# A factorised interaction tower on one Trainium2 core: one operand of VectorE's products moves to PSUM, and small memsets stand between its fold additions

## The chip, the cores and the metric

The kernel runs on one core of one Trainium2 chip. The metric is device time in microseconds (us) of one execution; lower is better. Engine names, as the profile has them: PE is TensorE, PEld its weight loads, DVE is VectorE, ACT is ScalarE, POOL is GpSimd, SP is SyncE. PSUM is the accumulation memory of eight banks, which TensorE, VectorE and ScalarE reach; SBUF is the working memory.

## The reference

For 512 samples, 26 embedding rows of 32 numbers are gathered from 26 tables. Two interaction layers follow, and a tower of three dense layers (everything is fp32):

```python
def _cin_layer(x_prev, x0, W, b):
    return jnp.einsum('bik,bjk,hij->bhk', x_prev, x0, W) + b[None, :, None]
x1 = _cin_layer(inputs, inputs, W1, b1)        # 128 outputs
x2 = _cin_layer(x1, inputs, W2, b2)            # 128 outputs
z = jnp.sum(jnp.concatenate([x1, x2], axis=1), axis=-1)

h = jnp.concatenate([z, dense_ctx], axis=1)    # 256 + 16 inputs
h = jnp.maximum(h @ W_top1 + b_top1, 0.0)      # 512
h = jnp.maximum(h @ W_top2 + b_top2, 0.0)      # 256
y = h @ W_top3                                 # 1
```

## The kernel before

The sum over the 32 embedding positions is used to turn both layers into products of fields: for each sample, "triples" hold the sum over positions of (field i x field j) x field l, and W1 and W2 are folded ahead of time into one weight per triple. The 512 samples are four tiles of 128. A tile's 128 partitions are 4 groups of 32 positions; a free axis of 32 slots counts samples inside a group. The fields are split at SPLIT = 14 into a low and a high half. Each half has its own rows of pairs, and they are called LOW and HIGH below.

**GpSimd** (L267 to L279) issues 104 indirect gathers, one per tile and field, into `emb`, which has two buffers. From tile 2 on it waits first until the tile before the last is transposed (`emb_ready`).

**VectorE** runs one list in order. First it sums W1 (L288 to L313) and clears buffers. Then come the fold additions, which add pieces of the folded weights into `fold_t`: 27 at L434, 9 at L445 and 68 at L406 (`hand_over`). Between them lies its work for tile 0. Per tile, that is:
- `place_fields` (L359): wait for the gathers of a part of the fields, transpose the part in 32 x 32 blocks from `emb` to `emb_t` (L364), and copy it to the diagonal blocks of `diag` (`spread_diag`, L235 to L240; one copy for each group, from 32 partitions). The parts are fields 0 to 13, 14 to 22, and 23 to 25, of 448, 288 and 96 elements per partition.
- `multiply_low` (L370): part 0, the 14 products of the LOW pairs (L338), and, from tile 1 on, their diagonal copies.
- `add_dense` (L486): add the dense inputs' share to the first tower layer of the tile before; it waits for that layer on TensorE.
- `multiply_high` (L390): parts 1 and 2, three products of L356 between them, then `diag_ready`, five products of L348 and 13 of L338. The first of the 13 (j = ONE) multiplies by a row of ones.

So `add_dense` of a tile stands between the low and the high half of the next tile. In tile 0, ScalarE makes all low diagonal copies and one of four of the others.

**TensorE** folds the weights (L549), computes the dense inputs' share (L557), transposes `fold_t` in groups of four (L563), and then works tile by tile: `make_triples` for LOW and HIGH (L606, 16 runs of four products over a ring of PSUM banks, `tri_ps`), `make_z` (L618, then L623 and L628), and the tower `layer1` (L648), `layer2` (L666), `layer3` (L676). LOW triples wait for `diag_ready`, HIGH triples for the last product of the tile. In tile 0 the HIGH group's transposes wait for the last fold addition (`added`) and stand between the two halves of the HIGH triples; `make_z` of tile 0 stands behind them. **ScalarE** copies each run of triples out of PSUM (L756) and does the tower's other steps.

PSUM's eight banks are four for `tri_ps` and one each for `z_ps`, `h1_ps`, `h2_ps` and `y_ps`; the last four also serve in turn (`tower_ps`) for the dense share and the groups of transposes.

Of the kernel before, what the change touches and what calls it, by code (L numbers as in the profile page):

```python
# [7 lines left out]
EMB = 32  # L8
# [9 lines left out]
BANKS = 4  # L18
# [54 lines left out]
EARLY, MOST = 4, 12  # L73

# [26 lines left out]
def build(nc, ids, tables, vecs, dense, w1, w2, wt1, wt2, out):  # L101
# [5 lines left out]
    with ctx:  # L107
# [33 lines left out]
        b2x = sb("b2x", [H, 1])  # L141

# [17 lines left out]
        z_ps = ctx.enter_context(nc.psum_tensor("z_ps", [P, 512], fp32))  # L160
        h1_ps = ctx.enter_context(nc.psum_tensor("h1_ps", [P, 512], fp32))
        h2_ps = ctx.enter_context(nc.psum_tensor("h2_ps", [P, 512], fp32))
        y_ps = ctx.enter_context(nc.psum_tensor("y_ps", [P, 512], fp32))
# [27 lines left out]
        emb_ready = sem("emb_ready")  # L191
        diag_ready = sem("diag_ready")
# [16 lines left out]
        z1_ps = h2_ps[:, TOP2:TOP2 + P]  # L209
# [4 lines left out]
        tower_ps = [z_ps, h1_ps, h2_ps, y_ps]  # L214
# [20 lines left out]
        def spread_diag(copy, spread_groups, first, stop):  # L235
# [46 lines left out]
        def _(dve):  # L282
# [47 lines left out]

            def rows_of(at, n):
                return pairs[:, :, at:at + n].rearrange("p s r -> p r s")

            def multiply_pairs(js):
                for j in js:
                    at, i = pairs_with(j)
                    n_i = min(j, FIELDS - 1) + 1 - i
                    last = nc.vector.tensor_tensor(  # L338
                        rows_of(at, n_i), emb_t[:, i:i + n_i, :],
                        emb_t[:, j:j + 1, :].broadcast_to([P, n_i, SLOTS]), ALU.mult)  # L340
                return last

            def multiply_base():

                at = START[HIGH] + SUMMED[HIGH] - pairs_with(0)[0]
                for j in range(BASE):
                    row = at + pairs_with(j)[0]
                    nc.vector.tensor_tensor(rows_of(row, j + 1), emb_t[:, 0:j + 1, :],  # L348
                                            emb_t[:, j:j + 1, :].broadcast_to([P, j + 1, SLOTS]), ALU.mult)

            def multiply_middle():

                at = SUMMED[LOW] + 1 - pairs_with(SPLIT)[0]
                for j in range(SPLIT, MID_STOP):
                    row, n_i = at + pairs_with(j)[0], j + 1 - SPLIT
                    nc.vector.tensor_tensor(rows_of(row, n_i), emb_t[:, SPLIT:j + 1, :],  # L356
                                            emb_t[:, j:j + 1, :].broadcast_to([P, n_i, SLOTS]), ALU.mult)

            def place_fields(n, part, and_diag=True):  # L359

                first, stop = PARTS[part]
                for f in range(first, stop):
                    dve.wait_ge(emb_in[f], 16 * (n + 1))
                nc.vector.transpose(emb_t[:, first:stop, :].rearrange("p f s -> p (f s)"),  # L364
                                    emb[:, n % 2, first * EMB:stop * EMB]).then_inc(emb_ready, 1)
                dve.wait_ge(emb_ready, len(PARTS) * n + part + 1)
                if and_diag:
                    return spread_diag(nc.vector.tensor_copy, range(GROUPS if n else BY_DVE), first, stop)

            def multiply_low(n):  # L370
# [16 lines left out]
                if n:  # L387
                    spread_diag(nc.vector.tensor_copy, range(GROUPS), 0, SPLIT)
# [11 lines left out]
            def hand_over(t, cols, b, rows, source):  # L400
# [4 lines left out]
                dst = fold_t[t][:, cols, at + rows.start - i:at + rows.stop - i]  # L405
                return nc.vector.tensor_tensor(dst, dst, source, ALU.add)  # L406
# [23 lines left out]
            for l in range(SPLIT, MID_STOP):  # L430
                for c2 in range(MID_STOP, FIELDS):
                    at = pairs_with(c2)[0] - START[HIGH]
                    dst = fold_t[HIGH][:, MID_STOP:c2 + 1, at + l - SPLIT]
                    nc.vector.tensor_tensor(dst, dst, fold_t[HIGH][:, l, at + MIDDLE:at + c2 + 1 - SPLIT], ALU.add)  # L434

            for turn in range(2):
# [3 lines left out]
                for l in range(MIDDLE):  # L440
                    for c in range(MIDDLE):
                        if (l > c) == turn:
                            row = pairs_with(SPLIT + max(l, c))[0] - START[HIGH] + min(l, c)
                            dst = fold_t[HIGH][:, MID_STOP:FIELDS, row]
                            last = nc.vector.tensor_tensor(dst, dst, middle[:, l, c, :], ALU.add)  # L445
# [35 lines left out]
            for g, (a, b) in enumerate(HIGH_GROUPS):  # L481
                dve.wait_ge(high_ps, g + 1)
                nc.vector.tensor_copy(fold[0:ROWS[HIGH], HIGH, a:b, :].rearrange("p l h -> p (l h)"),
                                      tower_ps[g][0:ROWS[HIGH], 0:(b - a) * H]).then_inc(high_used, 1)
# [29 lines left out]
        def _(pe):  # L514
            def keep_warm(matmuls):

                for _ in range(matmuls):
                    nc.tensor.matmul(y_ps[:, 0:P], ident[:], ident[:], start=True, stop=True)
# [37 lines left out]
            for m in range(TOP1 // P):  # L556
                nc.tensor.matmul(tower_ps[m][:, 0:(TILES - 1) * P], wt1d_sb[:, m * P:(m + 1) * P],  # L557
# [12 lines left out]
            for g, (a, b) in enumerate(EARLY_GROUPS):  # L570

                pe.wait_ge(dense_used, g + 1)
                transpose_group(tower_ps[g], HIGH, a, b).then_inc(early_ps, 1)
# [293 lines left out]
```

## Time and profile before

| | |
|---|---|
| Time, median of 3 runs | 190.97 us (190.38 to 193.04) |
| The profiled execution's own time | 190.4 us |
| Its span, first to last instruction | 188.6 us |
| PE busy | 155.3 us (82%) |
| DVE busy | 106.7 us (57%), 357 instructions |
| ACT busy | 96.7 us (51%) |
| POOL busy | 118.4 us (63%), 104 gathers of L277 |
| Mean granted TensorE clock | 0.919 of full speed |

Times in the rows are in us from the span's start, means of one instruction in ns. In a timeline a row is a stretch of like instructions: start, length, engine, line, operation, output <- inputs, shape, count, and in brackets the idle time ahead of it and what ended it. TensorE's fp32 matmuls count twice in a row's x. Instructions of one engine overlap at their ends, so the distance between two starts can be shorter than a duration.

### The profile page before, as it was taken

To read this page: it belongs to the slowest core of one execution; us is meant where nothing else is said; L and a number is where in the kernel's file an instruction comes from. 1 tells how busy PE (TensorE), PEld (TensorE's weight loads), DVE (VectorE), ACT (ScalarE), POOL (GpSimd) and SP (SyncE) were. 2 spreads that over 40 slices of the span, in tenths; PEclk is the share of its full clock that TensorE was granted. 3 is DMA by queue.
4 is the path that set the end of the run, shared out by engine and by line. 5 is a ranking of instruction groups with operands and counts; after the bars stand their busy time and mean duration, and the time that the engine had idled before them with its cause. 6 is when DMAs were issued, how large, how long until landed. Compare 5 with 4: busy or idle time off the path is not lost.

```text
span 188.6 us, 3486 instructions
## 1 busy us (share of the span) xinstructions
PE 155.3 (82%) x1274; PEld 149.7 (79%) x1274; DVE 106.7 (57%) x357; ACT 96.7 (51%) x218; POOL 118.4 (63%) x111
## 2 busy tenths in 40 slices
PE   6699995439999993259999961999999529999995
PEld 6599983349999993159999960999999419999983
DVE  1782899599980595588009928940396479200010
ACT  2189989916979011117992111379901206995011
POOL 5877778887887788777777877777788710000000
PEclk9999998556999999958999999589999997999999
DMA  6950000000000000110010001010000000000000
GB/s 144 388 181 16 14 14 7 14 7 16 7 10 14 16 10 10 12 16 12 12 17 14 7 10 16 12 12 14 14 7 8 12 7 0 0 0 2 0 3 0
DMA packets 5342, 5.08 MB, mean 27 GB/s; under 512 B 2353, under 2 KB 4529, under 8 KB 5330
## 3 DMA queue, kind: packets, MB, share of 16 engines
q0 software_dynamic: 3360, 1.72, 6.1%
q1 hardware_dynamic: 1906, 3.15, 4.8%
q8 instruction: 6, 0.10, 0.2%
q10 hardware_dynamic: 64, 0.07, 0.1%
q14 instruction: 6, 0.05, 0.1%
HBM read 4.93 MB, written 0.00 MB: 26 GB/s over the span
## 4 chain that ended last, share of the span: by engine, by line
POOL 61%; issue 17%; PE 16%; DMA 3%; POOLq 1%; DVE 1%; ACT 1%; DVEq 0%
POOL emb L277 61%; PE tri_ps L606 7%; PE z_ps L618 5%; DMA emb<-in_tbl,idx 1%; DMA idx<-in_ids 1%; PE h_ps L648 1%; PE tri_ps L648 1%; POOLq L107 1%; PE h_ps L666 1%; PE tri_ps L666 0%; PE h_ps L628 0%; DVE diag L239 0%; PE y_ps L676 0%; PE h_ps L623 0%; ACT h_sb L793 0%
## 5 line engine op out<-in xcount | busy, mean ns | idle before, releaser
L277 POOL DMA_INDIRECT emb<-in_tbl,idx x104 | 117.0, 1125 | 32.3 <-issue 31.4
L606 PE MATMUL tri_ps<-diag,pairs 128*112 128x108 f32 (+1 forms) x512 | 57.8, 282 | 11.8 <-DVE diag L239 11.8
L606 PEld LDWEIGHTS tri_ps<-diag,pairs 128*112 128x112 f32 (+1 forms) x512 | 57.3, 197 | 12.6 <-issue 12.6
L756 ACT COPY triples<-tri_ps 112x352 f32<-112x352 f32 (+1 forms) x64 | 49.7, 849 | 23.2 <-PE tri_ps L606 23.0
L338 DVE TENSOR_TENSOR pairs<-emb_t 128x384 f32<-128x384 f32 (+13 forms) x108 | 49.6, 615 | 0.1
L618 PE MATMUL z_ps<-triples,fold 106*128 106x128 f32 (+1 forms) x352 | 40.0, 275 | 0.0
L618 PEld LDWEIGHTS z_ps<-triples,fold 106*128 106x128 f32 (+1 forms) x352 | 39.6, 192 | 0.0
L364 DVE STREAM_TRANSPOSE emb_t<-emb 128x448 f32<-128x448 f32 (+2 forms) x12 | 5.6, 466 | 40.9 <-DMA emb<-in_tbl,idx 40.9
L239 DVE COPY diag<-emb_t 32x288 f32<-32x288 f32 (+2 forms) x42 | 16.7, 398 | 0.7
L772 ACT ACTIVATE z_sb<-z_ps,b2x 128x128 f32<-128x128 f32 x4 | 1.5, 368 | 26.4 <-PE z_ps L618 26.4
L505 DVE TENSOR_SCALAR h_sb<-tri_ps,vec_sb 128x128 f32<-128x128 f32 x2 | 0.6, 346 | 21.8 <-PE tri_ps L648 21.8
L666 PE MATMUL h_ps<-h_sb,wt_sb 128*128 128x128 f32 x56 | 7.8, 282 | 6.2 <-ACT h_sb L780 5.8
L549 PE MATMUL tri_ps<-w1s,w_sb 128*128 128x184 f32 x52 | 12.6, 324 | 0.0
L666 PEld LDWEIGHTS h_ps<-h_sb,wt_sb 128*128 128x128 f32 x56 | 6.8, 191 | 7.0 <-ACT h_sb L780 6.3
L549 PE MATMUL tri_ps<-w1c,w_sb 128*128 128x168 f32 x52 | 11.7, 306 | 0.0
L406 DVE TENSOR_TENSOR fold_t<-fold_t,cross 128x84 f32<-128x84 f32 (+23 forms) x50 | 10.8, 299 | 0.0
L765 ACT COPY stacked<-triples 12x512 f32<-12x512 f32 (+1 forms) x16 | 9.0, 563 | 0.3
L549 PEld LDWEIGHTS tri_ps<-w1c,w_sb 128*128 128x128 f32 x52 | 9.0, 190 | 0.0
L549 PEld LDWEIGHTS tri_ps<-w1s,w_sb 128*128 128x128 f32 x52 | 8.4, 191 | 0.0
L742 ACT COPY cross<-tri_ps 128x168 f32<-128x168 f32 x26 | 8.4, 322 | 0.0
L648 PE MATMUL h_ps<-z_sb,wt_sb 128*128 128x128 f32 x56 | 7.2, 277 | 0.0
L648 PEld LDWEIGHTS h_ps<-z_sb,wt_sb 128*128 128x128 f32 x56 | 6.6, 192 | 0.1
(95 smaller groups left out, 125.1 us busy)
## 6 DMA issues: line engine op xcount, KB each, us to landing
emb<-in_tbl,idx POOLq DMA_INDIRECT x104, 2.4
wt_sb<-in_W_top SPq DMA_DIRECT2D x2, 512.0 KB, 8.1
w_sb<-in_L_rec_W SPq DMA_DIRECT2D x1, 768.0 KB, 5.7
w_sb<-in_L_rec_W SPq DMA_DIRECT2D x1, 576.0 KB, 6.7
w_sb<-in_L_rec_W SPq DMA_DIRECT2D x1, 338.0 KB, 4.3
w_sb<-in_L_rec_W SPq DMA_DIRECT2D x1, 320.0 KB, 7.3
idx<-in_ids SPq DMA_DIRECT2D x1, 52.0 KB, 2.3
dense_sb<-in_dense_ctx ACTq DMA_DIRECT2D x1, 32.0 KB, 2.2
```

The costliest lines, as they stand in the source:

```text
L239: last = copy(diag[rows, :, g, first:stop], emb_t[rows, first:stop, :].rearrange("p f s -> p s f"))
L277: nc.gpsimd.indirect_dma_start(out=emb[:, t % 2, col:col + EMB], out_offset=None, in_=tables[f], in_offset=bass.IndirectOffsetOnAxis(ap=id ...
L338: last = nc.vector.tensor_tensor(rows_of(at, n_i), emb_t[:, i:i + n_i, :], emb_t[:, j:j + 1, :].broadcast_to([P, n_i, SLOTS]), ALU.mult)
L406: return nc.vector.tensor_tensor(dst, dst, source, ALU.add)
L549: last = nc.tensor.matmul(tri_ps[:, bank, at:at + weights.shape[1]], w2_sb[:, l, :], weights, start=True, stop=True)
L606: last = nc.tensor.matmul(tri_ps[0:ROWS[t], run % BANKS, q * width:(q + 1) * width], pairs[:, s, START[t]:START[t + 1]], diag[:, s, :, :]. ...
L618: last = nc.tensor.matmul(z_ps[:, 0:P], fold[0:ROWS[t], t, l, :], triples[0:ROWS[t], t, l, :], start=(t == LOW and l == FROM[t]), stop=(t ...
L648: last = nc.tensor.matmul(bank[:, cols], weight, x, start=(part == parts[0] and first), stop=(part == 2), skip_group_check=True)
L666: last = nc.tensor.matmul(bank[:, m * P:(m + 1) * P], wt2_sb[:, c, m * P:(m + 1) * P], h1_sb[:, c, :], start=(c == 0 and (m == 0 or shared ...
L742: nc.scalar.copy(cross[:, l, :, :].rearrange("h c i -> h (c i)"), bank[:, CROSS_AT:BELOW_AT]).then_inc(fold_used, 1)
L756: nc.scalar.copy(dst[:, r * PER_BANK:(r + 1) * PER_BANK, :, :], tri_ps[0:ROWS[t], run % BANKS, 0:PER_BANK * GROUPS * THIRD].rearrange("p ( ...
L765: last = nc.scalar.copy(stacked[QUAD * q:QUAD * q + N_HIGH, 0:m, :], triples[0:N_HIGH, HIGH, q:N_LOW:4, :])
```

## The change

VectorE now makes each transpose twice: first into two banks of PSUM (`emb_ps`, one for the low and one for the high fields), then into `emb_t` as before. The diagonal copies of VectorE read from PSUM; those of ScalarE still read `emb_t`. Of each product's two inputs, the factor that is repeated over the rows (field j) is read from PSUM; the other stays in SBUF. The products by ones become copies from PSUM. Ahead of each of the 104 fold additions stands a memset of one element per partition into `apart`, a buffer that nothing reads.

The two banks are found by putting `z_ps` and `h2_ps` into one bank (`zh_ps`), the other part of z and `y_ps` into another (`zy_ps`), and by giving `tri_ps` three banks in place of four. `tower_ps` has three banks, so the fourth group of a kind waits for the first one's copy.

```diff
-BANKS = 4
+BANKS = 3
+APART = 128
...
+            bank, base = (0, 0) if first < SPLIT else (1, SPLIT)
+            return emb_ps[:, bank, (first - base) * SLOTS:(stop - base) * SLOTS]
...
-                last = copy(diag[rows, :, g, first:stop], emb_t[rows, first:stop, :].rearrange("p f s -> p s f"))
+                last = copy(diag[rows, :, g, first:stop], placed[rows].rearrange("p (f s) -> p s f", s=SLOTS))
...
+            def let_pool_read():
+                at = next(apart_at)
+                nc.vector.memset(apart[:, at:at + 1], 0.0)
+            def factor(j, n):
+                return in_psum(j, j + 1).unsqueeze(1).broadcast_to([P, n, SLOTS])
...
-                    last = nc.vector.tensor_tensor(
-                        rows_of(at, n_i), emb_t[:, i:i + n_i, :],
-                        emb_t[:, j:j + 1, :].broadcast_to([P, n_i, SLOTS]), ALU.mult)
+                    if j == ONE:
+                        last = nc.vector.tensor_copy(
+                            rows_of(at, n_i), in_psum(i, i + n_i).rearrange("p (f s) -> p f s", s=SLOTS))
+                        continue
+                    last = nc.vector.tensor_tensor(rows_of(at, n_i), emb_t[:, i:i + n_i, :], factor(j, n_i), ALU.mult)
...
+                nc.vector.transpose(in_psum(first, stop), emb[:, n % 2, first * EMB:stop * EMB]).then_inc(emb_placed, 1)
                 nc.vector.transpose(emb_t[:, first:stop, :].rearrange("p f s -> p (f s)"),
                                     emb[:, n % 2, first * EMB:stop * EMB]).then_inc(emb_ready, 1)
+                dve.wait_ge(emb_placed, len(PARTS) * n + part + 1)
...
                 dst = fold_t[t][:, cols, at + rows.start - i:at + rows.stop - i]
+                let_pool_read()
                 return nc.vector.tensor_tensor(dst, dst, source, ALU.add)
...
             for g, (a, b) in enumerate(HIGH_GROUPS):
-                transpose_group(tower_ps[g], HIGH, a, b).then_inc(high_ps, 1)
+                if g >= len(tower_ps):
+                    pe.wait_ge(high_used, g - len(tower_ps) + 1)
+                transpose_group(tower_ps[g % len(tower_ps)], HIGH, a, b).then_inc(high_ps, 1)
```

Two places of VectorE's list show what moves. The first is tile 0, where part 1 of the fields is placed between fold additions. Before (L364 the transpose, L239 the diagonal copies, L356 the products of the first high fields, L406 the additions):

```order
L364 STREAM_TRANSPOSE emb_t<-emb 128x288
L239 COPY diag<-emb_t 32x32x9 x3
L356 TENSOR_TENSOR pairs<-emb_t 128x32
L356 TENSOR_TENSOR pairs<-emb_t 128x2x32
L356 TENSOR_TENSOR pairs<-emb_t 128x3x32
L406 TENSOR_TENSOR fold_t<-fold_t,cross 128x12
L406 TENSOR_TENSOR fold_t<-fold_t,cross 128x12x2
L406 TENSOR_TENSOR fold_t<-fold_t,cross 128x12x3
```

The same place in VectorE's list of the changed kernel (its own line numbers: L386 and L387 the two transposes, L249 the copies, L378 the products, L346 the memsets, L432 the additions):

```order
L386 STREAM_TRANSPOSE emb_ps<-emb 128x288
L387 STREAM_TRANSPOSE emb_t<-emb 128x288
L249 COPY diag<-emb_ps 32x32x9 x3
L378 TENSOR_TENSOR pairs<-emb_t,emb_ps 128x32
L378 TENSOR_TENSOR pairs<-emb_t,emb_ps 128x2x32
L378 TENSOR_TENSOR pairs<-emb_t,emb_ps 128x3x32
L346 MEMSET apart 128x1
L432 TENSOR_TENSOR fold_t<-fold_t,cross 128x12
L346 MEMSET apart 128x1
L432 TENSOR_TENSOR fold_t<-fold_t,cross 128x12x2
```

One transpose more stands ahead of the copies, and each addition has a memset ahead of it. The second place is a later tile, from `add_dense` (L492) through part 1. Before:

```order
L239 COPY diag<-emb_t 32x32x14 x4
L492 TENSOR_TENSOR h_sum<-h_ps,dense_h 128x512
L364 STREAM_TRANSPOSE emb_t<-emb 128x288
L239 COPY diag<-emb_t 32x32x9 x4
L356 TENSOR_TENSOR pairs<-emb_t 128x32
```

In the changed kernel VectorE has there (L520 is `add_dense`):

```order
L249 COPY diag<-emb_ps 32x32x14 x4
L520 TENSOR_TENSOR h_sum<-h_ps,dense_h 128x512
L386 STREAM_TRANSPOSE emb_ps<-emb 128x288
L387 STREAM_TRANSPOSE emb_t<-emb 128x288
L249 COPY diag<-emb_ps 32x32x9 x4
L378 TENSOR_TENSOR pairs<-emb_t,emb_ps 128x32
```

`add_dense` keeps its place ahead of the high fields; behind it stands one transpose more, and the copies read another memory.

## Rows read from the trace of the kernel before

**Rows 1.** List of waits: engine, line, waited for; total us, times, longest.

```profile
PE tri_ps L606 <- DVE diag L239: 11.8, 3, 4.8
```

**Rows 2.** TensorE's timeline: start, length, engine, line, shape, count, idle ahead.

```profile
58.16 10.01 PE L618 MATMUL z_ps<-triples,fold 112*128 112x128 f32 x88
...
82.28 14.54 PE L606 MATMUL tri_ps<-diag,pairs 128*112 128x108 f32 x128 [4.76 <-DVE diag L239]
96.66 10.01 PE L618 MATMUL z_ps<-triples,fold 112*128 112x128 f32 x88
...
107.84 1.95 PE L648 MATMUL h_ps<-z_sb,wt_sb 128*128 128x128 f32 x16
...
114.00 0.60 PE L676 MATMUL y_ps<-h_sb,vec_sb 128*1 128x128 f32 x4 [0.72 <-ACT h_sb L793]
...
154.77 14.13 PE L606 MATMUL tri_ps<-diag,pairs 128*112 128x108 f32 x128 [3.57 <-DVE diag L239]
168.74 10.01 PE L618 MATMUL z_ps<-triples,fold 112*128 112x128 f32 x88
```

**Rows 3.** GpSimd's gathers: the page's group of all 104, then its timeline.

```profile
L277 POOL DMA_INDIRECT emb<-in_tbl,idx x104 | 117.0, 1125 | 32.3 <-issue 31.4
...
38.20 3.13 POOL L277 DMA_INDIRECT emb<-in_tbl,idx  x1 [0.30 <-issue]
...
69.31 2.09 POOL L277 DMA_INDIRECT emb<-in_tbl,idx  x1 [0.30 <-issue]
...
90.38 0.95 POOL L277 DMA_INDIRECT emb<-in_tbl,idx  x1 [0.30 <-issue]
...
150.72 1.07 POOL L277 DMA_INDIRECT emb<-in_tbl,idx  x1 [0.30 <-issue]
```

**Rows 4.** VectorE's timeline, fold additions and tile 0, and tile 1's low products.

```profile
18.17 2.19 DVE L434 TENSOR_TENSOR fold_t<-fold_t 128x1 f32<-128x1 f32 x27 [3.35 <-ACT cross L742]
20.28 0.92 DVE L445 TENSOR_TENSOR fold_t<-fold_t,middle 128x9 f32<-128x9 f32 x9
...
22.35 0.65 DVE L364 STREAM_TRANSPOSE emb_t<-emb 128x448 f32<-128x448 f32 x1 [0.47 <-DMA emb<-in_tbl,idx]
...
35.33 0.48 DVE L364 STREAM_TRANSPOSE emb_t<-emb 128x288 f32<-128x288 f32 x1 [2.00 <-DMA emb<-in_tbl,idx]
...
37.49 3.01 DVE L406 TENSOR_TENSOR fold_t<-fold_t,cross 128x12 f32<-128x12 f32 x13
...
64.07 6.66 DVE L338 TENSOR_TENSOR pairs<-emb_t 128x32 f32<-128x32 f32 x14
```

**Rows 5.** VectorE's timeline, `add_dense` of tile 1 and the high half of tile 3.

```profile
109.83 0.69 DVE L492 TENSOR_TENSOR h_sum<-h_ps,dense_h 128x512 f32<-128x512 f32 x1 [1.35 <-PE h_ps L648]
...
149.54 0.48 DVE L364 STREAM_TRANSPOSE emb_t<-emb 128x288 f32<-128x288 f32 x1 [2.42 <-DMA emb<-in_tbl,idx]
...
153.44 0.28 DVE L364 STREAM_TRANSPOSE emb_t<-emb 128x96 f32<-128x96 f32 x1 [0.93 <-DMA emb<-in_tbl,idx]
...
155.62 5.73 DVE L338 TENSOR_TENSOR pairs<-emb_t 128x384 f32<-128x384 f32 x13
```

**Rows 6.** ScalarE's timeline: copies of triples in tile 3.

```profile
159.03 10.82 ACT L756 COPY triples<-tri_ps 112x352 f32<-112x352 f32 x14 [0.16 <-PE tri_ps L606]
```

**Rows 7.** VectorE's groups by shape: line, tiles, shape, count, busy us, mean ns, idle.

```profile
L239 DVE COPY diag<-emb_t 32x448 f32<-32x448 f32 x12 | 6.7, 558 | 0.1
L239 DVE COPY diag<-emb_t 32x96 f32<-32x96 f32 x15 | 3.5, 235 | 0.3
L285 DVE MEMSET w1s<- 128x12 f32 x1 | 0.1, 68 | 0.0
```

**Rows 8.** VectorE's timeline: copies from PSUM of 512 elements, one behind another.

```profile
54.28 0.69 DVE L483 COPY fold<-z_ps 106x512 f32<-106x512 f32 x1 [0.74 <-PE z_ps L563]
54.89 1.28 DVE L483 COPY fold<-h_ps 106x512 f32<-106x512 f32 x2
```

**Rows 9.** A slice of time: busy us (count) per engine, granted clock, DMA.

```profile
117.00:117.50 0.50, 0.00 (x0) 0.00 (x0) 0.47 (x3) 0.00 (x0) 0.50 (x1) 0.80 0.30 33
```

More of the change, by code:

```diff
@@ L141, in build @@
         b2x = sb("b2x", [H, 1])
+        apart = sb("apart", [P, APART])
         dense_h1 = sb("dense_h1", [P, TOP1 // P, (TILES - 1) * P])
@@ L348, in multiply_base @@
                     nc.vector.tensor_tensor(rows_of(row, j + 1), emb_t[:, 0:j + 1, :],
-                                            emb_t[:, j:j + 1, :].broadcast_to([P, j + 1, SLOTS]), ALU.mult)
+                                            factor(j, j + 1), ALU.mult)
             def multiply_middle():
@@ L356, in multiply_middle @@
                     nc.vector.tensor_tensor(rows_of(row, n_i), emb_t[:, SPLIT:j + 1, :],
-                                            emb_t[:, j:j + 1, :].broadcast_to([P, n_i, SLOTS]), ALU.mult)
+                                            factor(j, n_i), ALU.mult)
             def place_fields(n, part, and_diag=True):
@@ L387, in multiply_low @@
                 if n:
-                    spread_diag(nc.vector.tensor_copy, range(GROUPS), 0, SPLIT)
+                    spread_diag(nc.vector.tensor_copy, range(GROUPS), 0, SPLIT, in_psum(0, SPLIT))
             def multiply_high(n):
@@ L517, in keep_warm @@
                 for _ in range(matmuls):
-                    nc.tensor.matmul(y_ps[:, 0:P], ident[:], ident[:], start=True, stop=True)
+                    nc.tensor.matmul(z_ps, ident[:], ident[:], start=True, stop=True)
             def transpose_w1(bank, parts):
@@ L617, in make_z @@
                     for l in THIRDS[t]:
-                        last = nc.tensor.matmul(z_ps[:, 0:P], fold[0:ROWS[t], t, l, :], triples[0:ROWS[t], t, l, :],
+                        last = nc.tensor.matmul(z_ps, fold[0:ROWS[t], t, l, :], triples[0:ROWS[t], t, l, :],
                                                 start=(t == LOW and l == FROM[t]), stop=(t == HIGH and l == FIELDS - 1))
@@ L708, in _, with in_sbuf @@
         def _(act):
+            def in_sbuf(first, stop):
+                return emb_t[:, first:stop, :].rearrange("p f s -> p (f s)")
             act.dma_start(dense_sb[:], dense).then_inc(dense_in, 16)
@@ L805, in _ @@
                 nc.scalar.copy(fold[0:ROWS[HIGH], HIGH, a:b, :].rearrange("p l h -> p (l h)"),
-                               tower_ps[g][0:ROWS[HIGH], 0:(b - a) * H]).then_inc(early_used, 1)
+                               tower_ps[g % len(tower_ps)][0:ROWS[HIGH], 0:(b - a) * H]).then_inc(early_used, 1)
             act.wait_ge(cleared, 2)
             act.wait_ge(emb_ready, 1)
-            spread_diag(nc.scalar.copy, range(GROUPS), 0, SPLIT)
+            spread_diag(nc.scalar.copy, range(GROUPS), 0, SPLIT, in_sbuf(0, SPLIT))
             for g, (a, b) in enumerate(LOW_GROUPS):
@@ L815, in _ @@
                         act.wait_ge(emb_ready, part + 1)
-                        last = spread_diag(nc.scalar.copy, range(BY_DVE, GROUPS), *PARTS[part])
+                        last = spread_diag(nc.scalar.copy, range(BY_DVE, GROUPS), *PARTS[part], in_sbuf(*PARTS[part]))
                     last.then_inc(diag_shared, 1)
```

38 lines of the change are left out of this document (25 added, 13 removed).

## The prediction

> **What bounds the kernel now.** I read the list of waits first, then TensorE's timeline, then the timelines of GpSimd and VectorE against each other, then single shapes for prices.
>
> The waits show TensorE three times, 11.8 us in all, behind VectorE's diagonal copies of L239 [rows 1]. In TensorE's timeline the four tiles have one pattern: triples (L606, from 82.28 in tile 1 and 154.77 in tile 3), then 88 matmuls of L618 (`make_z`, from 58.16 in tile 0, 96.66 in tile 1, 168.74 in tile 3), then the tower [rows 2]. Ahead of those triples TensorE stands idle, 4.76 and 3.57 us. VectorE in turn idles there for gathered fields: 2.42 us ahead of 149.54 and 0.93 ahead of 153.44 [rows 5].
>
> So the gathers are late, and GpSimd (POOL) issues them. A gather with VectorE idle takes 0.95 us, plus 0.30 us of issue; all 104 take 117.0 us [rows 3], which is 117.0 - 104 x 0.95 = 18 us more than undisturbed ones. The long ones lie beside VectorE instructions with two SBUF operands: one of 3.13 us from 38.20 to 41.33, while VectorE runs 13 fold additions from 37.49 to 40.50; one of 2.09 us at 69.31, inside and behind the 14 pair products from 64.07 to 70.73 [rows 3, 4]. So GpSimd is held back by VectorE, ends its last gather at 151.79, and the last field is used at 153.44 [rows 3, 5].
>
> **What becomes the bound.** With 18 us less, the last field would be there at about 153.44 - 18 = 135. That is more than the rest can use: per tile there is a loop through TensorE and VectorE. `make_z` and the first tower layer take 109.79 - 96.66 = 13.13 us [rows 2]; only then may VectorE run `add_dense` (0.04 us later, 0.70 us) [rows 5], since it stands ahead of the high fields in VectorE's order; then the high fields are transposed and copied to the diagonal (149.54 to the triples' start at 154.77, less the idle 0.93: 4.30 us) [rows 2, 5]; then come the triples. The second half of the triples waits for VectorE's products, which end at 155.62 + 5.73 = 161.35, 6.58 us after the triples' start [rows 2, 5]; eight runs then go at ScalarE's pace of 10.82 / 14 = 0.773 us [rows 6]: 6.58 + 8 x 0.773 = 12.8 us at full clock. Loop: 13.13 + 0.04 + 0.70 + 4.30 + 12.8 = 30.97 us, against (168.74 - 96.66) / 2 = 36.04 us now.
>
> **The change part by part.**
>
> *104 memsets* stand ahead of 27 + 9 + 68 additions, all in tile 0. The price of one is between 33 and 78 ns: an addition of 1 to 9 elements costs (20.28 - 18.17) / 27 = 78 ns from start to start, and 2.19 - 26 x 0.078 = 0.16 us in itself, while a 12-element memset takes 68 ns in itself [rows 4, 7]; by the same share, its start to start is 33 ns. I take the middle, 55 ns. What they are meant to give, gaps for GpSimd, comes while GpSimd is no longer the bound, so they are cost.
>
> *Twelve more transposes*, into PSUM: 0.65, 0.48 and 0.28 us long [rows 4, 5]; back to back they overlap, I take 0.60, 0.40 and 0.22.
>
> *Diagonal copies from PSUM.* A copy of 448 takes 0.558 us and one of 96 takes 0.235 [rows 7]: (558 - 235) / 352 = 0.92 ns per element. Copies out of PSUM that read without a stride: 512 elements start 0.61 us apart [rows 8], and transposes of 448 and 96 show (0.65 - 0.28) / 352 = 1.05 ns per element [rows 4, 5], so 0.07 us is fixed. The copies read with a stride of 32 words, and no row has such a read from PSUM. Below: 1.05 ns, about what they cost now, so nothing. Above: the present copies beat 1.05 although they stride, so I suppose two streams at once; one alone would double 0.92, which adds 0.92 ns per element. I take this upper one, since the stride stays: +0.26 us for 288 and +0.09 for 96; for four of each 1.41 us per tile.
>
> *Products with a PSUM factor*: 13 of them, 2,880 elements, take 5.73 us [rows 5], 1.99 ns per element against 1.05 for a plain read: their strided writing hides the factor's read. The fixed part of a PSUM operand: 0.07 us [rows 8] against 78 ns less some 5 for the elements [rows 4]. I take nothing; at most it doubles, +78 ns.
>
> *Fewer banks*: triples have three PSUM banks in place of four. A bank is wanted back two runs later, 1.5 us at the pace of rows 6, and its copy takes about 0.8; nothing. The fourth high group of transposes waits for VectorE's first copy of 0.69 us [rows 8], most of it under the two groups between; I estimate +0.2 us, once.
>
> **Sum, tile 0.** VectorE's first 40 memsets: +2.2, less its 0.47 idle at 22.35 [rows 4]: +1.73. Second transpose +0.60. Then 28 memsets +1.54. The idle of 2.00 ahead of 35.33 [rows 4] goes: +1.87 there. Second transpose 0.40, three copies 0.79, 13 memsets 0.72: +3.78. Transpose 0.22 and copies 0.26: +4.26. The last 23 memsets 1.27: +5.53. TensorE waits for these additions ahead of the high group (its triples so far are only 3.78 later), so `make_z(0)` starts at 58.16 + 5.53 + 0.2 = 63.89 [rows 2]. This is the startup's loss.
>
> **Sum, tiles 1 to 3.** One loop is 30.97 + 0.62 for the transposes + 1.41 for the copies = 33.00 us. So `make_z(3)` starts at 63.89 + 3 x 33.00 = 162.9, and 168.74 - 162.9 = 5.85 us are won; what follows it is unchanged. The profiled execution took 190.4 us (span 188.6 and 1.8 around it) and is the fastest of those shown, 0.3% under the median 190.97. 190.4 - 5.85 = 184.5 us. GpSimd is out of this sum as long as its last field lands by VectorE's need for it: `make_z(2)` at 129.9 + 13.13 + 0.74 = 143.8, nearly 9 us behind the 135 above, so half of the delays could stay.
>
> **The rivals.**
>
> *Copies cost nothing more* (lower bound). Startup loses 1.05 us less, 62.83, and the loop is 31.59: `make_z(3)` at 157.6, 179.3 us. For it: rows 8 show PSUM read as fast as SBUF when there is no stride.
>
> *Every VectorE instruction with a PSUM operand costs more.* This is the one that ends slower. On the path lie 44 of them in tile 0 and 31 per tile after, 137 in all. From 5.85 / 137 = 43 ns each the gain is gone; from 71 ns each it is 2% slower (194.2). At 78 ns it gives 195.2. Against it: the starts 0.61 apart in rows 8. The Trainium skill, Perfetto Trace Analysis, section Optimizing Scalar/DVE Operations, gives about 60 ns for VectorE on SBUF and 125 on PSUM; by these 65 ns the sum would be 193.4 us, and rows 8 do not show them.
>
> *GpSimd is not freed.* If something other than the second SBUF operand holds it, its last gather still ends at 151.79 and the tail only grows by the last transpose and copies, 0.57 us: 191.0 us. For it: nothing shows GpSimd's inner waits. Against it: the long gathers begin and end with VectorE's work [rows 3, 4]. The Trainium skill, SBUF — State Buffer, section Who interferes with whom, infers that a `tensor_tensor` does not stall descriptor generation, since it takes only the read side of the shared ports. By that rule the products' new factor would free nothing; rows 3 and 4, 3.13 us beside additions alone, speak against it.
>
> *The clock falls ahead of the triples.* Behind the matmuls that end at 114.60 the granted clock is down to its lower level (0.80 mean in the slice from 117.0) [rows 2, 9], 2.4 to 2.9 us of idleness on. In the forecast TensorE idles 0.74 + 4.30 + 2.03 - 4.81 = 2.3 us (tower end 114.60 less 109.79 is 4.81). If it falls, triples take what they take now, 96.66 - 82.28 = 14.38 [rows 2], not 12.8, three times: 189.2 us.
>
> **How the numbers follow.** Chances: forecast 0.45, free copies 0.25, dearer PSUM operands (from 43 ns on) 0.12, falling clock 0.12, GpSimd not freed 0.06. The predicted time is the forecast's, 184.5. Memsets at 33 or 78 ns move every case by 104 x 0.022 = 2.3 us. The range leaves out the cheapest part of the free copies (179.3 less some of the 2.3, under 178.0) and the dear end of the PSUM operands (over 191.5), about 1 in 10 on either side; the forecast's own range is 182 to 187. Two per cent, about what a measurement of this kernel tells from no change, is 187.2 and 194.8 from the median: the forecast nearly always (0.41) and free copies (0.25) lie below, 0.66; above lies only the PSUM cost beyond 71 ns and some mishap, 0.07; 0.27 between.
>
> **What would show it.** Gathers at 0.95 us through the pair products, with the last ending near 133 to 136; VectorE without idleness ahead of the high fields' transposes, and arriving there from `add_dense`; `make_z(0)` near 64 and then steps of 33 us; copies of 288 near 0.70 us (0.44 if free); memset spacing near 55 ns; triples of 12.8 us at a granted clock of 1. I am wrong if gathers stay long beside products, if `make_z(0)` is past 67, or if steps are over 35 us.

## The result: 174.26 us, and the profile after

The changed kernel takes 174.26 us, median of 4 runs (174.10 to 174.63); the kernel before, measured beside it, 191.51 us (190.38 to 193.04). The ratio is 0.9097, with a 95% interval of 0.9027 to 0.9167. The profiled execution has a span of 172.8 us at a mean granted clock of 0.961, against 188.6 and 0.919. The prediction said 184.5 us and a range of 178.0 to 191.5: the direction was right, the size and the range were not.

TensorE's timeline after, as in [rows 2] (start, length, line, shape, count, in brackets the idle time ahead):

```profile
58.44 10.01 PE L652 MATMUL zh_ps<-triples,fold 112*128 112x128 f32 x88
...
77.20 6.54 PE L640 MATMUL tri_ps<-diag,pairs 128*112 128x108 f32 x64 [0.82 <-DVE diag L249]
...
89.97 10.01 PE L652 MATMUL zh_ps<-triples,fold 112*128 112x128 f32 x88
...
121.47 10.01 PE L652 MATMUL zh_ps<-triples,fold 112*128 112x128 f32 x88
...
140.24 12.90 PE L640 MATMUL tri_ps<-diag,pairs 128*112 128x108 f32 x128 [0.82 <-DVE diag L249]
152.97 10.01 PE L652 MATMUL zh_ps<-triples,fold 112*128 112x128 f32 x88
```

`make_z(0)` starts at 58.44 us (before 58.16), and the three loops behind it take 31.53, 31.50 and 31.50 us, where they took 38.50 in tile 0 to 1 and 36.04 on average after that [rows 2]. The idle time ahead of the triples is 0.82 us, not 4.76 and 3.57. GpSimd's gathers (group of all 104, and the last in its timeline), as in [rows 3], and two rows of the list of waits (engine, line, waited for: total us, times, longest):

```profile
L287 POOL DMA_INDIRECT emb<-in_tbl,idx x104 | 98.5, 947 | 32.3 <-issue 31.4
```

```profile
132.26 0.94 POOL L287 DMA_INDIRECT emb<-in_tbl,idx  x1 [0.30 <-issue]
```

```profile
DVE h_sum L520 <- PE h_ps L682: 15.0, 3, 5.6
...
PE tri_ps L640 <- DVE diag L249: 2.5, 3, 0.8
```

In this profile no gather takes over 1.03 us and nearly all take their undisturbed 0.94 or 0.95, the last starts at 132.26 us instead of 150.72, and VectorE now waits for TensorE (15.0 us ahead of `add_dense`), for fields 8.0 us where it was 40.9, and never ahead of the high half of a later tile. The page's row of the granted clock in 40 slices (a 9 is 90% of full speed or more) stays at 9 from slice 12 on:

```profile
PEclk9999999555899999999999999999999999999999
```

VectorE's additions at the place of [rows 4], each now with a memset of 0.06 us beside it, and its diagonal copies by shape, as in [rows 7]:

```profile
18.58 0.15 DVE L461 TENSOR_TENSOR fold_t<-fold_t 128x1 f32<-128x1 f32 x1 [3.37 <-issue]
18.60 0.06 DVE L346 MEMSET apart<- 128x1 f32 x1
18.66 0.16 DVE L461 TENSOR_TENSOR fold_t<-fold_t 128x2 f32<-128x2 f32 x1
...
20.97 0.17 DVE L473 TENSOR_TENSOR fold_t<-fold_t,middle 128x9 f32<-128x9 f32 x1
```

```profile
L249 DVE COPY diag<-emb_ps 32x448 f32<-32x448 f32 x12 | 7.4, 621 | 0.1
...
L249 DVE COPY diag<-emb_ps 32x288 f32<-32x288 f32 x15 | 6.8, 454 | 0.6
...
L249 DVE COPY diag<-emb_ps 32x96 f32<-32x96 f32 x15 | 3.9, 260 | 0.6
```

The memset starts 20 ns behind the start of an addition and ends before that addition does. From the first addition to the first of L473 lie 27 additions: (20.97 - 18.58) / 27 = 88.5 ns each, against 78 ns before [rows 4]. So a memset, 59 ns long in the mean, costs 10 ns. Two kernels of the next section bracket this: the same distance is 85 ns with the memsets alone (e4) and 75 ns in the changed kernel without them (e1), which makes 7 and 13 ns.

### The profile page after: what moved, and what is told of

The parts are those of the page before. It is cut to its first block, busy times and chain, and to the rows that moved or that the text cites. A ratio compares the mean times of both kernels' runs of the same rounds, so it can differ in the third digit from the quotient of the medians.

```text
span 172.8 us, 3612 instructions
## 1 busy us (share of the span) xinstructions
PE 151.6 (88%) x1274; PEld 144.9 (84%) x1274; DVE 112.3 (65%) x473; ACT 97.3 (56%) x218; POOL 99.9 (58%) x111
## 3 DMA queue, kind: packets, MB, share of 16 engines
q0 software_dynamic: 3360, 1.72, 6.7%
## 4 chain that ended last, share of the span: by engine, by line
PE 42%; POOL 33%; issue 13%; DVE 6%; DMA 3%; ACT 1%; DVEq 0%; POOLq 0%
POOL emb L287 33%; PE tri_ps L640 17%; PE zh_ps L652 17%; PE h_ps L682 3%; DVE diag L249 3%; DMA emb<-in_tbl,idx 2%; PE zy_ps L662 2%; DMA idx<-in_ids 1%; DVE pairs L362 1%; ACT triples L796 1%; PE tri_ps L682 1%; PE zy_ps L657 1%; DVE emb_ps L386 1%; PE zh_ps L700 1%; DVE pairs L378 1%
## 5 line engine op out<-in xcount | busy, mean ns | idle before, releaser
L287 POOL DMA_INDIRECT emb<-in_tbl,idx x104 | 98.5, 947 | 32.3 <-issue 31.4
L640 PE MATMUL tri_ps<-diag,pairs 128*112 128x108 f32 (+1 forms) x512 | 51.6, 263 | 2.9 <-DVE diag L249 2.5
L640 PEld LDWEIGHTS tri_ps<-diag,pairs 128*112 128x112 f32 (+1 forms) x512 | 50.6, 178 | 4.3 <-issue 3.3
L362 DVE TENSOR_TENSOR pairs<-emb_t,emb_ps 128x32 f32<-128x32 f32 (+6 forms) x104 | 46.4, 595 | 0.4
L652 PE MATMUL zh_ps<-triples,fold 106*128 106x128 f32 (+1 forms) x352 | 40.0, 275 | 0.0
L652 PEld LDWEIGHTS zh_ps<-triples,fold 106*128 106x128 f32 (+1 forms) x352 | 39.6, 192 | 0.0
L249 DVE COPY diag<-emb_ps 32x288 f32<-32x288 f32 (+2 forms) x42 | 18.2, 432 | 1.2
L700 PE MATMUL zh_ps<-h_sb,wt_sb 128*128 128x128 f32 x56 | 7.8, 282 | 4.8 <-ACT h_sb L820 4.3
L520 DVE TENSOR_TENSOR h_sum<-h_ps,dense_h 128x512 f32<-128x512 f32 x3 | 2.1, 692 | 15.0 <-PE h_ps L682 15.0
L700 PEld LDWEIGHTS zh_ps<-h_sb,wt_sb 128*128 128x128 f32 x56 | 6.8, 191 | 5.6 <-ACT h_sb L820 4.9
L432 DVE TENSOR_TENSOR fold_t<-fold_t,cross 128x84 f32<-128x84 f32 (+23 forms) x50 | 11.4, 292 | 0.0
L386 DVE STREAM_TRANSPOSE emb_ps<-emb 128x448 f32<-128x448 f32 (+2 forms) x12 | 5.8, 483 | 8.0 <-DMA emb<-in_tbl,idx 8.0
```

The lines of the kernel that those rows point to most:

```text
L249: last = copy(diag[rows, :, g, first:stop], placed[rows].rearrange("p (f s) -> p s f", s=SLOTS))
L287: nc.gpsimd.indirect_dma_start(out=emb[:, t % 2, col:col + EMB], out_offset=None, in_=tables[f], in_offset=bass.IndirectOffsetOnAxis(ap=id ...
L362: last = nc.vector.tensor_tensor(rows_of(at, n_i), emb_t[:, i:i + n_i, :], factor(j, n_i), ALU.mult)
L386: nc.vector.transpose(in_psum(first, stop), emb[:, n % 2, first * EMB:stop * EMB]).then_inc(emb_placed, 1)
L640: last = nc.tensor.matmul(tri_ps[0:ROWS[t], run % BANKS, q * width:(q + 1) * width], pairs[:, s, START[t]:START[t + 1]], diag[:, s, :, :]. ...
L652: last = nc.tensor.matmul(z_ps, fold[0:ROWS[t], t, l, :], triples[0:ROWS[t], t, l, :], start=(t == LOW and l == FROM[t]), stop=(t == HIGH ...
```

## The experiments

### The two halves of the change: what each is worth alone

Four kernels stand between before and after. The first takes the three memset calls out of the changed kernel; the second lets the products read both factors from SBUF again; the third gives back only VectorE's diagonal copies; the fourth puts the memsets alone into the kernel before. Cut from the edits below: in e2 the products by ones, copies from PSUM in the changed kernel, become products again; in e3 the copies of the low fields change in the same way; e4 also gets the helper `let_pool_read` and its buffer.

```diff
# e1: in all three places
-                let_pool_read()
# e2: factor of the products
-                return in_psum(j, j + 1).unsqueeze(1).broadcast_to([P, n, SLOTS])
+                return emb_t[:, j:j + 1, :].broadcast_to([P, n, SLOTS])
# e3: source of VectorE's diagonal copies
-                                       in_psum(first, stop))
+                                       emb_t[:, first:stop, :].rearrange("p f s -> p (f s)"))
# e4: in the kernel before, ahead of each fold addition
+                let_pool_read()
```

Expected of the kernel without memsets:

> The changed kernel without its 104 memsets; all else stays. Theory A (VectorE instructions with two SBUF operands, one straight behind the other, hold the gathers, and a memset between them lets one in): tile 0's gathers of 1.2 to 3.2 us come back beside the fold additions, some 6 us in all. GpSimd has little slack now: the last field is used at 138.1 in the changed kernel and was there at about 134.9, and each tile's gathers take 32.5 us against a loop of 31.5. So the last field lands some 3 us too late, and the time is 176 to 178 us, although VectorE saves about 10 ns per memset. Theory B (the memsets do nothing, only the PSUM operands count): gathers stay at 0.95 us and the time is 173 to 174 us.

Expected of the kernel with SBUF factors:

> The changed kernel, but both inputs of the pair products are read from SBUF again (products by ones too); the diagonal copies from PSUM, both transposes and the memsets stay. Theory A: the gathers beside the products lengthen again, 2.4 to 4 us per tile, the last gather ends near 143 and not 133.2, and the last field comes 7 to 9 us too late: 181 to 184 us. Rival (the gain came from TensorE's clock and VectorE's own work, the gathers are a side effect): the products take the same time from SBUF, so 174 to 175 us.

Expected of the kernel with diagonal copies from SBUF:

> The changed kernel, but VectorE's diagonal copies read emb_t in SBUF again; products with a PSUM factor and memsets stay. If these copies held the gathers, as copies that use two streams at once would: gathers beside them lengthen by 1 us or more per tile, the last field is 1 to 3 us too late, 175 to 177 us. If the products and additions alone held them: within 0.5 us of 174.3, and rather under it, since a copy of 448 takes 0.56 us from SBUF against 0.62 from PSUM.

Expected of the kernel before with memsets:

> The kernel before with the 104 memsets alone. Theory A: tile 0's long gathers beside the additions go (about 6 to 7 us), those beside the products stay, and since gathers bind this kernel to its end, the time falls by about as much: 183.5 to 185.5 us. Theory B (memsets do nothing): 190 to 192 us. The prediction's price of 55 ns each, hidden from the end by the gathers, would not show here; the spacing of the additions in the trace would show it: about 135 ns with that price, about 90 ns if a memset hides behind the addition ahead of it.

| kernel | us, median (range) | ratio to before | gathers, us in all |
|---|---|---|---|
| before | 191.61 (190.29 to 194.06) | | 117.0 |
| e4, memsets alone | 184.42 (182.37 to 186.85) | none given | 109.5 |
| e2, without PSUM factors | 182.86 (181.84 to 184.82) | 0.9596, 0.9481 to 0.9711 | 107.2 |
| e1, without memsets | 178.11 (176.36 to 178.26) | 0.9286, 0.9186 to 0.9386 | 104.2 |
| after | 174.26 (174.10 to 174.63) | 0.9097, 0.9027 to 0.9167 | 98.5 |
| e3, diagonal from SBUF | 173.73 (172.88 to 174.41) | 0.9085, 0.8998 to 0.9173 | 99.7 |

The times and gathers came out as the first theory of e1, e2 and e4 expected (e1 0.1 us above its range), and e3 as if its copies hold no gathers. The factors are worth 182.86 - 174.26 = 8.6 us, the memsets 178.11 - 174.26 = 3.9 us; the diagonal copies' new source gains nothing. From before down to the changed kernel, the less GpSimd is held, the shorter the time. Alone, either half brings more than as the second one (13.5 us for e1, 7.2 for e4, together 20.7 against 17.4 measured): they shorten the same queue of gathers. The 7.2 is rough, since e4's four runs spread over 4.5 us. (The changed kernel's row is from the set of runs shown above; a later set gave 174.60.)

In the kernel without memsets GpSimd's and VectorE's timelines show the hold: here are two of its four gathers over 1.1 us, each beside a run of additions.

```profile
38.30 2.76 POOL L287 DMA_INDIRECT emb<-in_tbl,idx  x1 [0.30 <-issue]
...
48.85 2.72 POOL L287 DMA_INDIRECT emb<-in_tbl,idx  x1 [0.30 <-issue]
```

```profile
37.20 3.02 DVE L431 TENSOR_TENSOR fold_t<-fold_t,cross 128x12 f32<-128x12 f32 x13
...
47.99 5.33 DVE L431 TENSOR_TENSOR fold_t<-fold_t,cross 128x14 f32<-128x14 f32 x23
```

What a late field then costs is seen in its TensorE timeline and in stretches of 3 us at the start of the triples of tiles 1 and 2 (the stretch and its length, then busy us and count of PE, PEld, DVE, ACT, POOL, then the granted clock, DMA share, GB/s):

```profile
77.43 14.13 PE L637 MATMUL tri_ps<-diag,pairs 128*112 128x108 f32 x128 [1.43 <-DVE diag L249]
91.39 10.01 PE L649 MATMUL zh_ps<-triples,fold 112*128 112x128 f32 x88
110.16 6.54 PE L637 MATMUL tri_ps<-diag,pairs 128*112 128x108 f32 x64 [0.82 <-DVE diag L249]
...
142.36 14.13 PE L637 MATMUL tri_ps<-diag,pairs 128*112 128x108 f32 x128 [1.50 <-DVE diag L249]
```

```profile
77.40:80.40 3.00, 2.97 (x19) 2.98 (x20) 3.00 (x13) 1.05 (x2) 2.35 (x3) 0.63 0.08 14
110.20:113.20 3.00, 3.00 (x31) 3.00 (x32) 3.00 (x13) 1.97 (x3) 2.08 (x4) 1.00 0.07 11
```

Behind a wait of 1.43 us (and behind 1.50 us in tile 3) the granted clock is mostly at its lower level, 1.2 GHz, early in the triples, and they take 14.13 us; behind 0.82 us it stays at 2.4 GHz and they take 12.8. In all of these tiles the tower's two waits, 1.45 and 0.72 us, lie just ahead, and the second layer behind the 1.45 us ran at 2.4 GHz, so a single wait of this length did not lower the clock there. So 0.6 us more of waiting cost a whole step 33.34 - 31.53 = 1.8 us. Two of the three steps without memsets pay about this (1.8 and 1.9 us), nearly the 3.9 us.

With the copies from SBUF (e3) the steps take 31.22, 31.25 and 31.13 us, 0.3 us under those of the changed kernel. A second profile of the same kernel (e11 below) has 31.47, 31.51 and 31.11 us, and TensorE waits there as long as in the changed kernel ahead of two tiles:

```profile
76.77 12.87 PE L641 MATMUL tri_ps<-diag,pairs 128*112 128x108 f32 x128 [0.82 <-DVE diag L249]
...
108.21 6.54 PE L641 MATMUL tri_ps<-diag,pairs 128*112 128x108 f32 x64 [0.79 <-DVE diag L249]
...
139.37 12.90 PE L641 MATMUL tri_ps<-diag,pairs 128*112 128x108 f32 x128 [0.43 <-DVE diag L249]
```

So the strided reads from PSUM cost a step 0 to 0.4 us, where 1.41 us were forecast.

### The price of one memset

The first kernel doubles the memsets, the next two put a one-element addition and a one-element copy in their place.

```diff
# e6, and a buffer twice as long
+                for _ in range(2):
...
                     nc.vector.memset(apart[:, at:at + 1], 0.0)
# e5
-                nc.vector.memset(apart[:, at:at + 1], 0.0)
+                nc.vector.tensor_tensor(apart[:, at:at + 1], w1_sb[:, 0, 1:2], w1_sb[:, 0, 2:3], ALU.add)
# e10
-                nc.vector.memset(apart[:, at:at + 1], 0.0)
+                nc.vector.tensor_copy(apart[:, at:at + 1], w1_sb[:, 0, 1:2])
```

Expected of two memsets:

> The changed kernel with two one-element memsets ahead of each fold addition in place of one: it doubles the cost in dispute. Theory A (a memset starts 20 ns behind the addition before it and lies beside its tail, so one adds about 10 ns to the distance of two additions): the second adds 10 to 20 ns each, make_z(0) starts 1 to 2 us later than 58.4, time 175 to 176.5 us. Rival B (the first hides in a slack that the addition leaves and the second does not, so it costs its own 55 to 60 ns): make_z(0) 5 to 6 us later, near 64, time 179 to 181 us.

Expected of the tiny additions:

> The changed kernel with each of the 104 one-element memsets put as a one-element addition of two SBUF values (same place, same size of output). Theory A (what lets GpSimd in is an instruction without a second SBUF operand, so that the run of two-operand additions is broken): the tiny addition is one more of the run and frees nothing; gathers beside the fold additions of tile 0 stay long (1.9 to 2.8 us, as without memsets), GpSimd's sum near 104 us, time 178 to 180 us. Rival B (any short instruction between two additions leaves a gap in which GpSimd gets in): gathers 0.95 throughout, sum 98 to 100 us, time 174 to 175.5 us.

Expected of the tiny copies:

> The changed kernel with each one-element memset put as a one-element copy of an SBUF value (one operand read, where the memset reads none and the tiny addition read two). Theory A (what opens the way for GpSimd beside long additions is an instruction that reads no second SBUF operand): gathers 0.95 to 1.05 throughout, sum 98.5 to 99.5 us. Rival B (only an instruction that reads nothing opens it): some gathers of tile 0 stay at 1.5 us and more, sum 101 to 104 us. For the price of one: if it costs as an addition of one element does (70 ns), make_z(0) starts at 63 to 64 us and the time is 178 to 180 us; if it hides as the memset does, make_z(0) at 58 to 59.5 us and the time 174 to 175.5 us.

Measured: two memsets 175.16 us (174.88 to 175.80; 0.9259, 0.9134 to 0.9383), tiny additions 179.99 us (179.88 to 180.84; 0.9517, 0.9387 to 0.9647), tiny copies 179.22 us (179.06 to 179.78; 0.9369, 0.9316 to 0.9421). The same 27 additions in the VectorE timelines, their first and the first of the next line, for two memsets, additions and copies in turn:

```profile
18.03 0.16 DVE L462 TENSOR_TENSOR fold_t<-fold_t 128x1 f32<-128x1 f32 x1 [3.38 <-issue]
18.05 0.07 DVE L347 MEMSET apart<- 128x1 f32 x2
...
20.62 0.16 DVE L474 TENSOR_TENSOR fold_t<-fold_t,middle 128x9 f32<-128x9 f32 x1
```

```profile
17.84 0.15 DVE L461 TENSOR_TENSOR fold_t<-fold_t 128x1 f32<-128x1 f32 x1
...
21.86 0.16 DVE L473 TENSOR_TENSOR fold_t<-fold_t,middle 128x9 f32<-128x9 f32 x1
```

```profile
18.44 0.15 DVE L461 TENSOR_TENSOR fold_t<-fold_t 128x1 f32<-128x1 f32 x1
...
22.11 0.16 DVE L473 TENSOR_TENSOR fold_t<-fold_t,middle 128x9 f32<-128x9 f32 x1
```

Distance of two additions: 2.59 / 27 = 96 ns with two memsets, 4.02 / 27 = 149 with an addition between, 3.67 / 27 = 136 with a copy. So a second memset costs 7 ns more than one alone; a copy costs 58 ns and an addition 71, against the 78 ns of before. And `make_z(0)` starts at 58.82 us with two memsets (0.4 us later, where 1 to 2 were expected), at 63.17 with copies and 63.80 with additions. So the forecast's 55 ns is about the price of the copy here, which reads one operand; the memset, which reads none, nearly hides.

For GpSimd the two differ too. Beside the last additions of tile 0 the kernel with tiny additions has the longest gather of all runs, and 103.4 us in all; the one with copies has 99.0 us in all and none over 1.23:

```profile
52.17 4.40 POOL L287 DMA_INDIRECT emb<-in_tbl,idx  x1 [0.31 <-issue]
```

```profile
L287 POOL DMA_INDIRECT emb<-in_tbl,idx x104 | 99.0, 952 | 32.3 <-issue 31.4 <-DMA idx<-in_ids 0.9
```

That fits the theory that a run of instructions with two SBUF operands holds GpSimd and any other kind breaks the run, but does not show it: it rests on one gather in one profile, and the other gathers beside additions in the kernel with tiny additions took at most 1.51 us, where the theory expected 1.9 and more.

### How many memsets

The next kernel keeps the memset ahead of every fourth addition only.

```diff
+                if at % 4 == 0:
                     nc.vector.memset(apart[:, at:at + 1], 0.0)
```

Expected of it:

> The changed kernel with a memset ahead of every fourth fold addition only (26 of 104). Theory A (a gather that is held gets all it needs in the first gap, so that it waits four additions, 0.35 us, at most): gathers of tile 0 up to 1.3 us, GpSimd's mean 955 to 970 ns, time 173.5 to 175 us, the loop's steps 31.5. Rival B (a gather needs many gaps, each lets a little of it through): with a quarter of the gaps most of the delay returns, gathers beside the additions 1.5 us and more, mean 980 to 1000 ns, time 176 to 178 us.

Measured: 174.54 us (173.86 to 174.76; 0.9221, 0.9103 to 0.9339), gathers 975 ns in the mean, steps of 31.51, 31.51 and 31.59 us. The time is that of the first theory; the mean gather lies between the two, and one gather of 3.16 us is as the rival had it. GpSimd's timeline, VectorE's memsets inside that gather, and TensorE's last triples:

```profile
47.94 3.16 POOL L287 DMA_INDIRECT emb<-in_tbl,idx  x1 [0.30 <-issue]
...
135.29 0.95 POOL L287 DMA_INDIRECT emb<-in_tbl,idx  x1 [0.30 <-issue]
```

```profile
48.60 0.06 DVE L347 MEMSET apart<- 128x1 f32 x1
...
49.84 0.06 DVE L347 MEMSET apart<- 128x1 f32 x1
...
50.64 0.06 DVE L347 MEMSET apart<- 128x1 f32 x1
```

```profile
139.46 12.90 PE L641 MATMUL tri_ps<-diag,pairs 128*112 128x108 f32 x128 [0.91 <-DVE diag L249]
```

The gather lies across three memsets and ends behind the third, so one gap doesn't always let it through. Nor does one ahead of every addition: a gather of 3.35 us stood beside such additions in e4, one of 2.18 in e9 below, and one of 1.72 in a second profile of the changed kernel. What decides when a gap suffices stays open. The run also measures the slack: the last gather starts 3.03 us later than in the changed kernel while the last triples start 0.78 us earlier, 3.8 us in all, and the wait ahead of them is 0.91 us instead of 0.82. So gathers may come about 3.7 us later before TensorE notices.

### A faster order

VectorE idles ahead of `add_dense` and is late behind it. Both kernels have the diagonal copies from SBUF (e3) and place fields 14 to 22 ahead of `add_dense` and no longer behind it: e8 for tiles 1 and 2, e9 for tile 1 alone.

```diff
                 multiply_low(n)
+                if n == 1:        # e8: n < TILES - 1
+                    place_fields(n, 1)
+                    multiply_middle()
                 add_dense(n - 1)
```

Expected of e8:

> The changed kernel with the diagonal copies from SBUF (as in the earlier experiment, 173.73 us) and, for tiles 1 and 2, the transposes, diagonal copies and products of fields 14 to 22 put ahead of the dense addition, into the 4.2 us that VectorE idles there; tile 3 keeps its order, since its gathers land too late. Theory A (the wait of TensorE for the diagonal, 0.46 to 0.57 us a tile, is all that this work costs): two steps of the loop 0.5 to 0.6 us shorter each, their triples start without a wait, time 172.3 to 173.2 us. Rival B (the moved work runs past the first layer's end and delays the dense addition, so that the tower pays): no step shorter, h_sum later than h_ps by 0.3 us and more, time 173.7 to 174.5 us.

Measured: 172.68, 173.73, 176.46 and 176.74 us, with a median of 175.09 outside both forecasts; the profiled execution is the last of these. Its timelines of VectorE and TensorE in tile 2:

```profile
89.30 0.66 DVE L386 STREAM_TRANSPOSE emb_ps<-emb 128x448 f32<-128x448 f32 x1 [9.74 <-DMA emb<-in_tbl,idx]
...
103.25 0.68 DVE L521 TENSOR_TENSOR h_sum<-h_ps,dense_h 128x512 f32<-128x512 f32 x1
```

```profile
99.03 1.95 PE L686 MATMUL h_ps<-z_sb,wt_sb 128*128 128x128 f32 x16
104.65 3.78 PE L704 MATMUL zh_ps<-h_sb,wt_sb 128*128 128x128 f32 x16 [3.67 <-ACT h_sb L824]
```

Tile 2's first fields land only at 89.30, so the moved work pushes `add_dense` 103.25 - 100.98 = 2.27 us behind the first layer. TensorE waits 3.67 us for the second layer's input (1.45 in the other tiles), and the second layer itself takes 3.78 us instead of 2.05: that step takes 36.06 us, the first one 30.22. The page's row of the granted clock has its second dip there, in slices 24 to 26:

```profile
PEclk9999999555899999999999975599999999999999
```

The profile of an execution near 173 us was not taken, so this explains the profiled execution and not the spread of the four; whether all of them lose there was not seen. The next kernel leaves tile 2's order alone.

Expected of e9:

> The kernel with diagonal copies from SBUF, with fields 14 to 22 of tile 1 alone placed ahead of the dense addition; tiles 2 and 3 keep the order of the changed kernel. Theory A (the move fails in tile 2 only because its fields 0 to 13 land too late, at 89.3 us, so that the work meant for an idle VectorE runs past the first layer's end): tile 1's step 30.1 to 30.4 us as in the run that moved two tiles, tile 2's and 3's 31.1 to 31.3, no wait of TensorE over 1.5 us in the loop, time 172.4 to 173.1 us, some 1.0 us under its base in the same set of runs. Rival B (the microsecond gained in tile 1 is given back in tile 2, where the gathers set the pace): steps 30.2 and then 32.0 or more, time within 0.3 us of the base.

Expected of its base (e11) and of the changed kernel once more (e12):

> The changed kernel with the diagonal copies from SBUF once more, as the base of the run that moves tile 1's fields: 173.2 to 174.0 us, steps of the loop 31.1 to 31.3.

> The changed kernel itself once more on the same chip, to set the version above beside it: 174.0 to 174.6 us, steps 31.5, some 0.5 us over the one with diagonal copies from SBUF.

Measured side by side: e9 172.74 us (172.53 to 173.14; 0.9023, 0.8987 to 0.9060), its base 173.82 (173.75 to 174.71; 0.9093, 0.9054 to 0.9133), the changed kernel 174.60 (174.10 to 174.91; 0.9120, 0.9082 to 0.9158), before 191.56. As its first theory expected, e9 is about 1 us under its base. Its TensorE timeline:

```profile
58.83 10.01 PE L656 MATMUL zh_ps<-triples,fold 112*128 112x128 f32 x88
...
76.71 12.52 PE L644 MATMUL tri_ps<-diag,pairs 128*112 128x108 f32 x128
89.06 10.01 PE L656 MATMUL zh_ps<-triples,fold 112*128 112x128 f32 x88
...
120.32 10.01 PE L656 MATMUL zh_ps<-triples,fold 112*128 112x128 f32 x88
...
151.45 10.01 PE L656 MATMUL zh_ps<-triples,fold 112*128 112x128 f32 x88
```

Steps of 30.23, 31.26 and 31.13 us, against 31.47, 31.51 and 31.11 in the base: tile 1 gains its microsecond, none is given back. The new order is worth 173.82 - 172.74 = 1.1 us. This version is 1.9 us under the changed kernel, its runs apart from those of the other two. The remaining 0.8 us between base and changed kernel is the diagonal copies' source; those runs overlap.

## Why the prediction was wrong in size, point by point

- **What bounds before, and that the change lifts it: right.** The gathers were late, VectorE's instructions with two SBUF operands held them, and with a factor in PSUM and memsets between additions all 104 take 98.5 us, the last ending at 133.2 (forecast: 133 to 136). The rival that GpSimd is not freed fell with that. The Trainium skill, SBUF — State Buffer, section Who interferes with whom, infers that a `tensor_tensor` does not stall descriptor generation; the 8.7 us of gathers' time by which e2 and the changed kernel differ (107.2 and 98.5), with the factor's place the main difference, speak against it for these gathers, which read their indices (`idx`) from SBUF. What in a gather is held, no run shows.
- **The step that failed: the price of a memset.** The prediction took 55 ns, 5.73 us in tile 0; measured are 10 ns (7 to 13), 1.0 us. Its lower bound of 33 ns was worked out as a share of the memset's own 68 ns, as though every instruction took a place in the row. The rows had an overlap in them already (27 additions of 0.16 us at 78 ns), and no bound for an instruction that hides wholly in it was drawn. A lower bound of about nothing was missing, and so the range did not reach down to the result.
- **The second failed term: the diagonal copies.** 0.92 ns more per element was taken for the strided read, 1.41 us a tile. Measured: (621 - 260) / 352 = 1.03 ns per element in all, 1.05 being the plain read of the prediction's own lower bound; a copy of 288 takes 454 ns against 434 before, one of 96 260 against 235 [rows 7], 0.18 us for four of each; in the steps 0 to 0.4 us a tile (e3, e11). That lower bound was right, and was carried as a rival (0.25).
- **The sum.** Forecast `make_z(0)` 63.89, measured 58.44: 5.45 us, some 4.7 from the memsets and most of the rest from the copies, for which the forecast had 1.05. Forecast loop 33.00, measured 31.5: 3 x 1.5 = 4.5 us. 184.5 - 5.45 - 4.5 = 174.55, and the profiled execution took 174.63. Both errors have the same sign, and the lower end of the range had room for one: free copies gave 179.3, and memsets at their 33 ns 2.3 us less, but only part of that was taken in.
- **"So they are cost": wrong.** Memsets pay 3.9 us net (e1), since GpSimd is not as far out of the sum as the 9 us of slack said. That slack was counted from `make_z(2)` of the forecast, 129.9; with cheap memsets and copies this comes at 121.47, so fields are wanted 8.4 us sooner. By the same count 0.4 us would be left; the measured 3.7 us (e7) are more, since the last field is wanted not behind `add_dense` (135.25 in the changed kernel, the transpose of fields 14 to 22) but at the last transpose, 3.2 us later:

```profile
138.45 0.32 DVE L386 STREAM_TRANSPOSE emb_ps<-emb 128x96 f32<-128x96 f32 x1
```

  Without memsets the last gather starts 138.09 - 132.26 = 5.8 us later, more than that. A slack worked out from a slow forecast shrinks with every term that comes out cheaper.
- **Products with a PSUM factor cost nothing: right.** The rival of dearer PSUM operands fell. The groups by shape, of before and of after, for the products of 384 elements:

```profile
L338 DVE TENSOR_TENSOR pairs<-emb_t 128x384 f32<-128x384 f32 x12 | 11.0, 915 | 0.0
```

```profile
L362 DVE TENSOR_TENSOR pairs<-emb_t,emb_ps 128x384 f32<-128x384 f32 x8 | 7.2, 901 | 0.0
```

  With a PSUM factor they take 14 ns less here, and 892 to 916 ns in all profiles that have one. The Trainium skill, Perfetto Trace Analysis, section Optimizing Scalar/DVE Operations, gives about 125 ns on PSUM and 60 on SBUF; an estimate from it, 65 ns more per operation, would have given 193.4 us by the prediction's sum. 901 against 915 ns shows no such price, and the copies of 288 and 96 are 20 and 25 ns dearer.
- **The clock: right by luck.** The forecast had TensorE idle 2.3 us ahead of the triples and the clock stay up. It idles 0.82 us, since the copies were cheap, and the triples take 12.8 us. At 1.43 us (e1) the clock fell, and the triples took 14.0 us from start to start, so with the idle time that it forecast this term would most likely have failed too.

## What to carry to other kernels

Price an instruction by the distance of two starts with and without it, and draw the bound "it hides wholly" wherever rows of that engine overlap; here a memset of one element cost 10 ns, a copy or an addition in its place 58 and 71. Where two terms of a sum rest on choices between bounds, let the range hold both at their far ends together. And work a slack out again for the fastest case, since it is there that the next engine becomes the bound.

## What the runs showed of the hardware that was not expected

- A one-element memset between VectorE's additions starts 20 ns behind an addition's start and adds 10 ns (7 to 13); a second one 7 ns; a one-element copy of an SBUF value adds 58 ns.
- VectorE reads PSUM with a stride of 32 words at 1.03 ns per element (621 and 260 ns for 448 and 96), against 0.92 for the same copy from SBUF [rows 7]; two later profiles of copies from SBUF (e3, e11) give 0.98 and 0.83.
- A gather beside back-to-back additions with two SBUF operands took up to 3.20 us in the kernel before, and 4.40 with one-element additions between them (e5); beside products with one factor in PSUM, 0.95 in the changed kernel. Gaps by memset shorten the gathers in most places and not in all (3.16 us across three of them in e7).
- Behind the tower's waits of 1.45 and 0.72 us, a third wait of TensorE of 0.82 us left the clock at its upper level; behind a third of 1.43 us it fell early in the triples, and the step was 1.8 us longer for 0.6 us of waiting (e1).
